# Key scales in PSUM, key and value biases by row tiles, a reordered value-scale chain, early key loads, and head copies on DVE

**Trace summary.** How to read it: one execution, slowest core, us unless ns; L and a number is a source line. 1 busy time by engine, 2 the same in 40 slices (tenths; PEclk the granted TensorE clock), 3 DMA queues, 4 the chain that set the end, 5 groups by cost and what they waited for, 6 DMA issues and landing times. The chain is left out here.

```text
span 1017.4 us, 26531 instructions; the slowest of 8 cores (1003.8 to 1017.4 us)
## 1 busy us (share of the span) xinstructions
PE 935.6 (92%) x10832; PEld 482.2 (47%) x10832; DVE 853.0 (84%) x1063; ACT 825.2 (81%) x1372; POOL 653.4 (64%) x756
## 2 busy tenths in 40 slices
PE   7899999957799999999999999999998788888986
PEld 4789999833233333333333333333333456533332
DVE  5999999989899999999999999999982244577845
ACT  3588888869399999999999999999999352388843
POOL 4666666554388888888888888888888330413510
PEclk7999999956599999999999999999999899899998
DMA  7156675367123341133312332133000368400000
GB/s 171 53 135 167 148 174 148 91 115 99 45 92 51 50 51 29 23 51 51 49 19 34 51 51 35 17 50 51 3 2 2 71 153 92 161 2 1 3 1 10
DMA packets 41545, 66.16 MB, mean 65 GB/s; under 512 B 7032, under 2 KB 37284, under 8 KB 39868
## 3 DMA queue, kind: packets, MB, share of 16 engines
q1 hardware_dynamic: 41424, 64.47, 33.2%
HBM read 49.00 MB, written 15.46 MB: 63 GB/s over the span
## 5 line engine op out<-in xcount | busy, mean ns | idle before, releaser
L1118 ACT ACTIVATE v_front<-PS,rounds 126x512 f32<-126x512 f32 (+1 forms) x832 | 505.9, 677 | 12.7 <-PE PS L1005 11.2
L1142 DVE TENSOR_REDUCE mx_a<-PS 128x1 f32<-128x992 f32 x416 | 486.0, 1189 | 29.1 <-PE PS L988 17.7
L969 POOL TENSOR_SCALAR v_front<-v_front 126x1024 f16<-126x1024 f32 (+1 forms) x416 | 428.8, 1031 | 82.3 <-ACT v_front L1118 72.5
L1024 PE MATMUL PS<-v_front,ones_a 126*32 126x256 f32 x3264 | 266.4, 392 | 3.9 <-DMA v<-d_vsum 1.8
L446 PE MATMUL PS<-wkv_parts,ctx_parts 128*128 128x256 f16 (+1 forms) x1224 | 161.8, 274 | 1.6 <-POOL ctx_parts L496 1.6
L446 PEld LDWEIGHTS PS<-wkv_parts,ctx_parts 128*128 128x128 f16 (+1 forms) x1224 | 118.4, 99 | 17.2 <-issue 2.4
L1024 PEld LDWEIGHTS PS<-v_front,ones_a 126*32 126x32 f32 x3264 | 65.9, 108 | 127.3 <-POOL v_front L969 84.8
L1027 PE MATMUL PS<-v_front,v 128*16 128x256 f16 x1632 | 122.8, 275 | 0.0
L532 POOL TENSOR_TENSOR v<-v 126x512 f16<-126x512 f32 x51 | 59.0, 1157 | 73.8 <-ACT v L683 73.8
L1005 PE MATMUL PS<-Q_a,v_front 51*128 51x256 f16 x1020 | 100.8, 274 | 2.4 <-ACT v_front L1118 0.9
L988 PE MATMUL PS<-v_front,Q_a 51*128 51x496 f16 x520 | 99.3, 379 | 1.5 <-DVE mx_a L1142 1.4
(11 more groups left out here) (344 smaller groups left out, 1102.5 us busy)
## 6 DMA issues: line engine op xcount, KB each, us to landing
v<-in_ctxT_dram SPq DMA_DIRECT2D x50, 252.0 KB, 3.9
d_k<-v SPq DMA_DIRECT2D x32, 378.0 KB, 5.6
v_front<-d_k SPq DMA_DIRECT2D x30, 200.8 KB
v_front<-d_k SPq DMA_DIRECT2D x30, 199.4 KB
K_a<-d_k SPq DMA_DIRECT2D x18, 200.8 KB
K_a<-d_k SPq DMA_DIRECT2D x18, 199.4 KB
v_back<-in_ctxT_own_dram SPq DMA_DIRECT2D x1, 1601.0 KB, 9.2
d_k<-k1p SPq DMA_DIRECT2D x2, 800.5 KB, 8.0
```

Of the source, the lines that this page charges most:

```text
L969: g.tensor_scalar(p[0:KT, k % RE, xs, :], e[0:KT, k % RE, xs, :], 1.0, SHIFT, ALU.mult, ALU.add).then_inc(rounded, 1)
L1024: pe.matmul(out(x, 2 * HD), ones[0:r, :], e[0:r, k % RE, x, :], start=(g == 0), stop=False, **where(x))
L1118: a.activation(e[0:KT, k % RE, 2 * h:2 * h + js, :].rearrange("p x t -> p (x t)"), self.PS[0:KT, (2 * k + h) % E_BANKS, 0:js * T], ACT.Exp ...
L1142: v.tensor_reduce(mx[:, n % 2, t, c:c + 1], banks[:, :, 0:CW], AX.XY, ALU.max).then_inc(ring_taken, 1)
```

**Starting point.**

| what | value |
|---|---|
| time before, median of 3 runs | 1018.26 us (1015.61 to 1058.86) |
| profiled execution, its own time | 1019.16 us |
| its span on the slowest core | 1017.4 us (cores 1003.8 to 1017.4) |
| PE busy | 935.6 us, 92% |
| DVE busy | 853.0 us, 84% |
| ACT busy | 825.2 us, 81% |
| POOL busy | 653.4 us, 64% |

**Reference program.**

```python
def _fq_sym(x, axis):
    s = jnp.max(jnp.abs(x), axis=axis, keepdims=True) / 127.0
    s = jnp.maximum(s, 1e-08)
    return jnp.clip(jnp.round(x / s), -127.0, 127.0) * s      # straight-through form left out here
...
q = (x @ Wq + bq).reshape(1, B * N, H, hd)
kv = (cond @ Wkv + bkv).reshape(1, -1, 2, H, hd)              # 8 x 1601 = 12,808 keys, H = 16, hd = 16
...
q = _fq_sym(q * scale, axis=-1)
k = _fq_sym(k, axis=-1)                                       # a scale for each key and head
v = _fq_sym(v, axis=2)                                        # a scale for each column, over all keys
attn = jax.nn.softmax(jnp.einsum('bhqd,bhkd->bhqk', q, k), axis=-1)
attn = _fq_unsigned(attn, axis=-1)                            # 255 steps up to each row's maximum
out = jnp.einsum('bhqk,bhkd->bhqd', attn, v)
```

**Patch.** Keys' scales `sk` move from SBUF to a PSUM bank; values' projections now have two PSUM banks in turn instead of three. From group 4 on the biases come first, as two products of three rows and 512 columns for a whole bank each, on PE rows 0 to 2 and 32 to 34, in place of four products of 96 rows and 256 columns. The operations on keys no longer split the last group. The values' scale and its reciprocal are worked out on 2 numbers for each partition ahead of the broadcast by PE, no longer on 256 after it, and two ACT copies bring them to SBUF. Head 0's keys are loaded while the last stores still run. In the attention DVE, not ACT, copies `O` at each head's end.

```diff
-            sk = self.sb(ctx, "k_scale", [P, 2, GT, HEADS])
+            sk = self.PS[:, SCALE_BANK, 0:2 * GT * HEADS].rearrange("p (r t h) -> p r t h", r=2, t=GT)
...
+            def bank_of(g, y):
+                return (g % PR, PR + g % 2)[y]
...
+                sp.wait_ge(bias_ready, 4)
+                for y in range(2):
+                    sp.dma_start(bias_rows[32 * y:32 * y + 3, :], bp[0:96:32, y * D:(y + 1) * D]).then_inc(bias_placed, 16)
...
-                for s in range(NG // SG - AHEAD, NG // SG):
-                    store(s)
+                done = lambda s: [sp.wait_ge(stored[i], 16 * 2 * len(range(i, s + 1, 2))) for i in range(2)]
...
+                store(tail)
+                sp.wait_ge(kv_ready, NG)
+                done(half - 1)
+                self.load_first_ones(sp)
+                self.load_first_keys(sp, 0, 0, sh.HKEYS[0])
+                store(tail + 1)
+                done(tail - 1)
+                self.load_first_keys(sp, 1, 0, early)
+                store(tail + 2)
+                done(tail + 2)
+                self.load_first_keys(sp, 1, early, sh.HKEYS[1])
...
                         pe.wait_ge(k_seen, g - PR + 1)
-                        pe.wait_ge(v_taken, g - PR + 1)
+                    if g >= 2:
+                        pe.wait_ge(v_taken, g - 1)
...
+                    if g >= BIAS_AT:
+                        for y in range(2):
+                            r = slice(32 * y, 32 * y + 3)
+                            pe.matmul(self.PS[:, bank_of(g, y), :], all_ones[r, :], along(bias_rows[r, :], 1, GT), start=True, stop=True)
...
-                            last = pe.matmul(kv, pick[0:96, 0:rows], bp[0:96, y * D:(y + 1) * D], start=False, stop=True)
+                            if g < BIAS_AT:
+                                last = pe.matmul(kv, pick[0:96, 0:rows], bp[0:96, y * D:(y + 1) * D], start=False, stop=True)
...
-                pe.matmul(self.PS[:, MAX_BANK, 0:D], self.onesf[:, :], spread[:, :, :].rearrange("p c k -> p (c k)"),
+                pe.matmul(self.PS[:, RECIP_BANK, 0:D], self.onesf[:, :], spread[:, 0, :, :].rearrange("p c k -> p (c k)"),
+                          start=True, stop=True).then_inc(all_recip, 1)
+                pe.wait_ge(spread_ready, 2)
+                pe.matmul(self.PS[:, MAX_BANK, :], self.onesf[:, :], spread[:, :, :, :].rearrange("p i c k -> p (i c k)"),
                           start=True, stop=True).then_inc(all_max, 1)
...
-                L(v.tensor_tensor(self.v_top[:, 0, :], self.v_top[:, 0, :], self.v_top[:, 1, :], ALU.max))
                 v.sem_inc(top_ready, 1)
                 v.wait_ge(top_turned, 1)
...
-                v.wait_ge(all_max, 1)
-                L(v.tensor_scalar(self.v_scale[:, :], self.PS[:, MAX_BANK, 0:D], 1.0 / 127.0, 1e-8, ALU.mult, ALU.max))
-                L(v.reciprocal(self.PS[:, RECIP_BANK, 0:D], self.v_scale[:, :]))
-                L(v.tensor_copy(self.v_recip[:, :], self.PS[:, RECIP_BANK, 0:D]))
+                L(v.tensor_reduce(top[:, 0, :], self.PS[:, TOP_BANK, :].rearrange("p (c k) -> p c k", c=2), AX.X, ALU.max))
+                L(v.tensor_scalar(top[:, 1, :], top[:, 0, :], 1.0 / 127.0, 1e-8, ALU.mult, ALU.max))
+                L(v.reciprocal(top[:, 2, :], top[:, 1, :]))
+                for i, x in enumerate((2, 1)):
+                    v.tensor_tensor(spread[:, i, :, :], along(self.idf[:, :], 1, 2), along(top[:, x, :], 2, P), ALU.mult).then_inc(spread_ready, 1)
+                v.wait_ge(all_recip, 1)
...
+                a.wait_ge(all_max, 1)
+                a.activation(self.v_recip[:, :], self.PS[:, MAX_BANK, 0:D], ACT.Copy)
+                a.activation(self.v_scale[:, :], self.PS[:, MAX_BANK, D:], ACT.Copy)
...
-                        if g == LAG - 1 and n >= 1 and h == 0:
-                            gather(n - 1)
-                gather(HEADS - 1)
...
+                def gather(n):
+
+                    v.wait_ge(av_done, (n + 1) * NSL)
+                    if n >= 4:
+                        v.wait_ge(folded, n // 4)
+                    if n >= 4 and n % 4 == 0:
+                        v.tensor_copy(folds[:, n // 4 - 1, :], FOLDED).then_inc(folds_taken, 1)
+                    v.tensor_copy(og[:, n % 4, :], O).then_inc(gathered, 1)
+
+                gather_at = {ring.index(("piece", n + 1, AHEAD + GATHER_AT)): n - 1 for n in range(1, HEADS - 1)}
                 for i, (kind, n, j) in enumerate(ring):
                     banks = pair(i)
+                    if i in gather_at:
+                        gather(gather_at[i])
```

More of the change, by code:

```diff
@@ L138, in build @@
             self.q0_loaded = self.sem(ctx, "q_loaded_a0")
+            self.k0_loaded = [self.sem(ctx, f"k_loaded{b}_a0") for b in range(KEY_SLOTS)]
             self.dv = self.sem(ctx, "dve_chain")
@@ L161, in build @@
                 self.Q0 = self.sb(first, "Q_a0", [P, HEADS, sh.T], F16)
+                self.K_first = self.sb(first, "K_a0", [P, sh.KWIDE], F16)
                 self.first_key_inputs(first)
@@ L270, in first_keys @@
         Q_STORED_AT, Q_LOADED_AT = 6, 30
-        TOP_BANK, MAX_BANK = 0, 1
-        assert PR == 3 and NG % PR == 0
+        TOP_BANK, MAX_BANK, SCALE_BANK = 0, 1, 5
+        BIAS_AT = 4
+        assert PR == 3 and AHEAD == 3 and NG % SG == 0
         with ExitStack() as ctx:
-            sizes = [4, NT * D, 2 * T, 2 * D, D, NT * D, NT * D, 2 * T, 2 * G, 6 * NT, 2 * NT, 3 * NT, LK // 2 + 1]
+            sizes = [4, NT * D, 2 * T, 2 * D, D, NT * D, NT * D, 2 * T, 2 * G, 6 * NT, 2 * NT, 3 * NT, 4 * D, D, LK // 2 + 1]
             ends = [sum(sizes[:i]) for i in range(len(sizes) + 1)]
             spare = self.v_back[:, :, :].rearrange("p t d -> p (t d)")
-            raw, xn, xT, Wq, bq, qt, q_parts, q_partsT, st, stats, mean_var, root, some_ones = (
+            raw, xn, xT, Wq, bq, qt, q_parts, q_partsT, st, stats, mean_var, root, bt, bm, some_ones = (
                 spare[:, a:b] for a, b in zip(ends, ends[1:]))
@@ L286, in first_keys @@
             stats, mean_var = stats.rearrange("p (t k) -> p t k", t=NT), mean_var.rearrange("p (t k) -> p t k", t=NT)
+            bt, bm = bt.rearrange("p (i n) -> p i n", i=2), bm.bitcast(BF16)
             some_ones = some_ones.bitcast(F16)[0:sh.NK // LK, 0:LK]
@@ L298, in first_keys @@
             Wp = self.sb(ctx, "wkv_parts", [P, 2, 2, 2 * D], F16)
-            cp = self.sb(ctx, "ctx_parts", [P, 2, RX, 2, GW + P - KT], F16)
-            bt = self.sb(ctx, "bkv_rest", [P, 2, 2 * D])
+            assert 2 * RX * 2 * (GW + P - KT) <= sh.KWIDE
+            cp = self.K_first[:, 0:2 * RX * 2 * (GW + P - KT)].rearrange("p (i x c n) -> p i x c n", i=2, x=RX, c=2)
             bp = self.sb(ctx, "bkv_parts", [P, 2 * D], BF16)
-            bm = self.sb(ctx, "bkv_mid", [P, 2 * D], BF16)
             pick = self.sb(ctx, "bkv_rows", [P, P], BF16)
-            sk = self.sb(ctx, "k_scale", [P, 2, GT, HEADS])
+            sk = self.PS[:, SCALE_BANK, 0:2 * GT * HEADS].rearrange("p (r t h) -> p r t h", r=2, t=GT)
+            bias_rows = self.sb(ctx, "bkv_few", [P, D], BF16)
+            all_ones = self.sb(ctx, "ones_few", [P, P], BF16)
+            bias_placed = self.sem(ctx, "bkv_placed")
             rk = self.sb(ctx, "k_recip", [P, 2, GT, HEADS])
@@ L307, in first_keys @@
             least = self.sb(ctx, "k_least", [P, GT, HEADS])
-            top = self.sb(ctx, "v_top_T", [P, 2])
-            spread = self.sb(ctx, "v_spread", [P, 2, P])
+            top = self.sb(ctx, "v_top_T", [P, 3, 2])
+            spread = self.sb(ctx, "v_spread", [P, 2, 2, P])
             top_ready, top_turned = self.sem(ctx, "v_top_ready"), self.sem(ctx, "v_top_turned")
-            spread_ready, all_max = self.sem(ctx, "v_spread_ready"), self.sem(ctx, "v_all_max")
+            spread_ready, all_max, all_recip = (self.sem(ctx, n) for n in ("v_spread_ready", "v_all_max", "v_all_recip"))
             q0_zeroed = self.sem(ctx, "q0_zeroed")
@@ L376, in _ @@
                         self.load_queries(sp)
-                for s in range(NG // SG - AHEAD, NG // SG):
-                    store(s)
+                done = lambda s: [sp.wait_ge(stored[i], 16 * 2 * len(range(i, s + 1, 2))) for i in range(2)]
+                tail = NG // SG - AHEAD
+                half = -(-sh.HKEYS[0] // (SG * GW))
+                early = tail * SG * GW - sh.HKEYS[0]
+                store(tail)
[9 more added lines that the diff above has]
+                self.load_first_keys(sp, 1, early, sh.HKEYS[1])
             @block.tensor
@@ L442, in _ @@
                             rows = P if n == KT else n
-                            kv = self.PS[0:rows, 2 * (g % PR) + y, j * D:(j + 1) * D]
+                            kv = self.PS[0:rows, bank_of(g, y), j * D:(j + 1) * D]
                             for c in range(2):
                                 for x, (ci, wi) in enumerate(PRODUCTS):
```

(54 more changed lines are left out.)

10 lines of the change are left out of this document (3 added, 7 removed).

**Estimate beforehand.** The prediction took PE, never idle, to bound the key groups. Gains of 9 (bias products), 2 (end of keys), 1 (early keys) and 7 (heads) made 19 us, near 999; allowing for losses, likeliest 1002 us, range 990 to 1014.

**Outcome.** The kernel now needs 0.62% more time.

| | before | after |
|---|---|---|
| median, us | 1016.3 | 1022.1 |
| ratio, 95% interval | | 1.0062 [1.0045, 1.0078] |
| profiled execution, its own time, us | 1019.16 | 1026.45 |
| its span, us (cores) | 1017.4 (1003.8 to 1017.4) | 1024.6 (1012.0 to 1024.6) |

What follows compares the result with a forecast made beforehand.

Steps and rivals of the forecast that it cites:

- a 0.4 us copy at each head's end: Heads: DVE has room for 0.4 us a head, being idle 21.4 us in 450 us.
- Early keys: End of the keys: loading head 0's keys early removes PE's 4.06 us wait, for a gain of 1 us.
- The bias pair: Key groups: two bias products on different PE rows replace four costing about 0.43 us; 9 us gained over 47 groups.
- PE bounds the key groups: Key groups: PE never idles, 3.50 us a group; a shorter DVE product with the scale would not help this bound.
- the two products overlap: Key groups: the two new bias products, on different PE rows, run at the same time.
- 0.2 us less in each group: Key groups: the saving expected from the overlapping bias products in each of 47 groups, 9 us in all.
- four score products: Evidence for overlap: four 496-column products on two row halves took 1.01 us at clock 0.50, against 1.65 us one after another.
- The heads: Attention: moving 14 copies of `O` off ACT saves 0.64 us a head; 7 us of 10 kept.
- third: Heads: part of the 10 us given back because DVE takes pieces in order and PE waits for the copy.
- The end of the keys: End of the keys: 1.76 us reciprocal goes, broadcast and ACT's copies take most back; with the last group unsplit, 2 us.
- The rival that was named: Key groups and heads: two value banks delay PE 0.5 us in 47 groups, ring stalls; about 1040 us; over 2% slower 0.05.

**Why the prediction was wrong.**

It said 1002 us, in 990 to 1014, from 19 us of gains. Measured were 1022.1 us beside 1016.3 before, a ratio of 1.0062. By the means of the cores the gains were about 6 us, and the change also brought two costs of about the same size that the sum didn't have, 6.1 and 6.5 us. The slower result is these two costs; the miss of some 25 us is half these costs and half gains that were counted too high.

**First cause: the order of DVE's queue at the last head, +6.1 us.** The prediction asked whether DVE has time for a 0.4 us copy at each head's end, and didn't read what stands behind the last copy: the quantising of the output projection's weights. ACT had waited for the last head before; now DVE does, idle for 30.4 us, and starts 6 us of work on which PE's next products depend only after it. The four products of the next part came 11.9 us after the copy, where it had been 6.9, and took 3.73 us in place of 2.29, as means of the cores. On core 1 PE had waited 3.65 us, and its granted clock was then 0.50 of 2.4 GHz (1.2 GHz) where it had been 1.00. With the weights quantised ahead of the last copy, and nothing else changed, the stretch behind the last exponential was 221.1 us (227.1 with the change, 221.0 before it) and the kernel took 1016.34 us. With the copies back on ACT it was 221.5 us.

**Second cause: early keys, counted as a gain of 1 us, cost 6.5.** The prediction saw PE's 4.06 us wait for keys that would go, and it went. It didn't ask what the new waits hold up. The load of the last keys waits for the last stores and stands inside a block whose end all engines await: on core 7 no engine computed from 210 to 218 us. With that load alone moved behind the block's end, 4.0 of the 6.5 us came back, and the kernel took 1018.11 us. The rest lies in the last stores: with loads issued ahead of them they took 7.1 us to land, without them 3.6, as means of the cores, and ACT may not overwrite their source sooner. With all loads late the first maximum came 27.6 us after the last key product in place of 34.1, and the wait for keys, back again, cost 0.6 us between first maximum and first exponential (33.9 against 33.4).

**The bias pair: 9 us predicted, 1.7 measured for the whole stretch.** That PE bounds the key groups held: without bias products, on a core with a full clock, a group took 3.07 us, not 3.49. That the two products overlap held as well: 0.39 us for both. The step that failed is "0.2 us less in each group"; it was 0.03. The prediction took the overlap from four score products and put the changes between one split of PE's rows and another at nothing. Here a lone pair stands among products on all 128 rows, and PE's loads pause 0.10 us ahead of it and 0.23 us behind it. So the pair cost 0.42 us, where the four had cost 0.44. The kernel before had such pauses to read, ahead of score products of 51 rows and behind them, at a clock of 0.99 to 1.00 on core 3:

```profile
237.06 0.10 PEld L988 LDWEIGHTS PS<-K_a,Q_a 51*128 51x128 f16 x2 [0.18 <-issue]
237.38 0.17 PEld L1047 LDWEIGHTS PS<-v,v_strip 126*102 126x102 f16 x2 [0.22 <-issue]
```

The Trainium skill, in TensorEngine Tiling (Array Packing), Key Properties, says: "Changing tiling mode (not just tile) drains the TensorE". The trace agrees, with those 0.33 us a pair, though it calls part of them only "issue"; no run took the mode change alone away.

**The heads: 7 us predicted, 0.4 measured, and runs with the same heads differ by more (524.0 to 525.3 us).** ACT's copies did cost 0.64 us a head, and DVE had room. But one PSUM bank takes the heads' sums, and PE starts the next head's only after the copy, whoever makes it: 0.38 us by ACT, 0.42 by DVE, and in both traces PE's weight load begins 0.12 us after the copy's end. The two steps from one group of eight products to the next around a head's end took 2.71 us before and 2.68 after: ACT's next exponentials were no longer late, but DVE's next maximum was, and PE waited for the bank that it frees. ACT, freed of the copy, stood idle instead, 10.8 us in 450. With the copies back on ACT the heads took 525.2 us against 524.6. The "third" given back should have been nearly all. That the single bank is what holds is read from the timeline; no run gave the sums a second one.

**The end of the keys: 2 us predicted, 3.3 measured.** The shorter chain and the unsplit last group, which no run took apart, brought more than was counted, as the late loads show (27.6 us against 30.9 before); early keys hid it.

**The slow side.** The rival that was named, PE held back by two value banks and a stalled ring, didn't come: PE was busy for 120 of 120 us in the groups on seven cores and for 119.4 on the eighth. The slower result came from the last turn of a loop, which no term of the sum touched, and from the early keys, which stood in the sum as a gain.

**What stays open.** With late keys and weights first together the kernel took 1012.01 us, 0.9976 [0.9955, 0.9998] of before, so what is left of the change is worth about 2.4 us. Why the last stores land later behind loads was not taken apart. Nor was the move of the keys' scale to PSUM run by itself.

**What to carry to other kernels.**

When work moves to another engine, read what stands behind it in that engine's queue: a short operation that waits long makes all later ones wait too, and the last turn of a loop is where it shows. A wait put ahead of a barrier is a wait of every engine, whatever it was meant to save. Work that is freed on an engine is worth nothing where the next stage can't start before the same result is there. Count groups by an operation that occurs once in each, and compare the means of all cores before one core's line is taken for the cause.

**What was unexpected of the hardware.**

DVE's product of 126 x 512 took 677 ns with its scale in PSUM and 1305 to 1313 ns with it in SBUF, beside POOL. It wasn't all a gain: on core 7 POOL's subtraction then went from 1107 to 1556 ns, and DVE's running maximum, which has two operands in SBUF, from 678 to 807; on core 0 POOL's stayed at 1109 ns and DVE's went to 1284. The time lost in a group was 0.63 us before, and 0.58 and 0.61 us on these two cores after. The Trainium skill (SBUF — State Buffer, section SBUF: two separate sides) tells of a port pair that DVE and GpSimd share as an exclusive lock, "not a bandwidth split", which the one that starts first holds for its whole instruction, DVE among them when it has two inputs in SBUF. These numbers agree, as one of the two always pays.

With the bias products gone, cores 0 to 3 showed granted clocks between 0.81 and 1.00 in 2 us slices, 0.90 in the mean of 60 to 180 us, and cores 4 to 7 stayed at 1.00. With the bias products in place all eight had 1.00 there. A whole die at 0.81 is the 13/16 which the Trainium skill names for its peak-current limit (TensorE: Matmul & The Clock Gate, Seeing it yourself). That page would have every kernel with three cores of a die in dense matmuls at that clock; here PE was busy all the time at 1.00 with the bias products, so the measurement decides. The lower clock was seen in one trace of that kernel, and no run shows that the missing products caused it. On those cores most of what the missing products would have given was lost to it: 3.36 to 3.45 us a group in place of 3.07, from 3.49 with them.
